# Gather gate one tile later, ten first columns in one load, selections four tiles ahead

## The diff under test

In the loop over the tiles three things differ. GpSimd's wait ahead of each run of five gathers asks for one more summed tile: the first of the preceding run, where it asked for the last of the run before that. VectorE and ScalarE read the ten first columns of a group of ten tiles at the head of the group, in one call, where each read one ahead of every tile. And VectorE makes selections four tiles ahead instead of three, each after the add of the first column instead of before it, so that its own wait for the tile's sum falls away beside that for ScalarE's copy.

```diff
-AHEAD = 3
+AHEAD = 4
...
+        def first_columns(engine, t):
+
+            return nc.values_load_multi_w_load_instructions(q0[0:1, bass.ds(t, UN)], engines=(engine,),
+                                                            min_val=0, max_val=N + 1)[1]
+
...
-                            pool.wait_ge(agg_ok, done(i + k - GS))
+                            pool.wait_ge(agg_ok, done(i + k - GS + 1))
...
+                        firsts = first_columns(mybir.EngineType.DVE, t)
                         for k in range(UN):
-                            r0 = dve.value_load(q0[0:1, bass.ds(t + k, 1)], min_val=0, max_val=N + 1)
-                            dve.wait_ge(agg_ok, done(i + k + 1))
-                            select(t + k + AHEAD, k + AHEAD)
                             dve.wait_ge(edge_ok, done(i + k))
                             dve.sem_inc(dve_tick, 1)
                             dve.wait_ge(ev_ok, done(i + k + 1))
-                            col = agg_t[:, :, bass.ds(r0, 1)]
+                            col = agg_t[:, :, bass.ds(firsts[k], 1)]
                             v.tensor_tensor(col, ps_a[k % GS][:, :, 0:1], col, ALU.add).then_inc(edge_ok, 1)
+                            select(t + k + AHEAD, k + AHEAD)
...
+                    firsts = first_columns(mybir.EngineType.Activation, t)
                     for k in range(UN):
                         i = ib * UN + t
-                        r0 = act.value_load(q0[0:1, bass.ds(t + k, 1)], min_val=0, max_val=N + 1)
                         hold(agg_ok, done(i + k + 1))
                         hold(ev_ok, done(i + k))
-                        a.activation(agg_t[:, :, bass.ds(r0 + 1, P - 1)], ps_a[k % GS][:, :, 1:P], ACT.Copy)\
+                        a.activation(agg_t[:, :, bass.ds(firsts[k] + 1, P - 1)], ps_a[k % GS][:, :, 1:P], ACT.Copy)\
```

## The program it belongs to

```python
def layer(h, params):
    W, b, g, beta = params
    h = h * norm_out
    agg = jax.ops.segment_sum(h[src], dst, num_segments=n)
    agg = agg * norm_in
    out = agg @ W + b
    out = _layer_norm(out, g, beta)
    out = jax.nn.gelu(out, approximate=False)
    return (out, None)
h, _ = jax.lax.scan(layer, features, (Ws, bs, ln_g, ln_b))
return _layernorm(x + h, axis=-1)
```

## Where the time went without the edit

| what | before |
|---|---|
| median of 3 runs | 1516.43 us (1508.31 to 1522.93) |
| the profiled execution, time / span | 1525.21 us / 1523.5 us |
| mean granted TensorE clock | 0.825 |
| TensorE matmuls busy | 1073.5 us, 70% |
| VectorE busy | 881.5 us, 58% |
| GpSimd busy | 843.2 us, 55% |
| ScalarE busy | 528.2 us, 35% |
| tile sums (L1200) busy / idle before them | 369.3 us / 187.0 us |
| tile sums, first and last start | 277.6 us, 1231.1 us |

### One profiled run, no edit

The page is one execution under the profiler, slowest core; times in us unless marked ns, Lnnn a source line. Parts: engine busy times, 40 slices in busy tenths (PEclk is TensorE's granted clock), DMA queues, the critical chain, the costliest instruction groups (busy, mean ns, idle before and its releaser), DMA issues.

```text
span 1523.5 us, 29286 instructions
## 1 busy us (share of the span) xinstructions
PE 1073.5 (70%) x6235; PEld 881.3 (58%) x6235; DVE 881.5 (58%) x2153; ACT 528.2 (35%) x853; POOL 843.2 (55%) x1023
## 2 busy tenths in 40 slices
PE   7865379677796696786786797779957899990000
PEld 7643124565676685676676685668856777870000
DVE  7645578446455464473573375437743347775876
ACT  5332230223333333333333332433334434431445
POOL 1654300545645465466466465556656646666885
PEclk9755559788898898898998898999989999995555
DMA  0960000532714515326227323652265676456998
GB/s 4 351 217 2 2 1 1 174 89 105 213 56 139 164 64 173 111 89 207 74 92 210 116 77 124 185 152 76 89 190 169 192 264 246 176 193 202 308 321 277
DMA packets 98038, 224.52 MB, mean 147 GB/s; under 512 B 14496, under 2 KB 14496, under 8 KB 97968
## 3 DMA queue, kind: packets, MB, share of 16 engines
q0 software_dynamic: 34432, 104.72, 23.4%
q1 hardware_dynamic: 57200, 107.52, 19.6%
q10 hardware_dynamic: 6336, 11.54, 2.1%
HBM read 137.91 MB, written 85.82 MB: 147 GB/s over the span
## 4 chain that ended last, share of the span: by engine, by line
PE 51%; DMA 14%; issue 10%; POOL 9%; DVE 9%; ACT 4%; DVEq 2%; ACTq 1%; POOLq 1%; SPq 0%
PE ps_a L1200 10%; PE ps_y L1220 10%; PE ps_y L1221 9%; PE ps_y L1225 9%; DMA rows<-h_rows,slot 7%; POOL rows L456 4%; POOL rows L507 4%; DMA h_rows<-rows 3%; DMA rows<-h_rows,idx_f 2%; PE ps_a L1115 2%; PE ps_y L1216 2%; DVE agg_t L607 2%; ACT agg_t L958 2%; PE ps_a L1181 2%; DMA w_raw<-in_bs 1%
## 5 line engine op out<-in xcount | busy, mean ns | idle before, releaser
L1200 PE MATMUL ps_a<-sel,rows 128*128 128x128 f32 x2560 | 369.3, 302 | 187.0 <-DMA rows<-h_rows,slot 120.0
L1200 PEld LDWEIGHTS ps_a<-sel,rows 128*128 128x128 f32 x2560 | 338.9, 212 | 218.9 <-issue 215.8
L456 POOL DMA_INDIRECT rows<-h_rows,slot x290 | 277.1, 955 | 158.3 <-issue 118.6
L464 POOL TENSOR_TENSOR s_lo<-agg_t,s_hi 128x512 fp32r<-128x512 f32 x168 | 216.4, 1290 | 239.5 <-ACT s_hi L1000 239.5
L995 ACT ACTIVATE agg_t<-ps_a 128x508 f32 x320 | 190.7, 596 | 391.5 <-PE ps_a L1200 369.0
L789 DVE TENSOR_SCALAR sel<-iota,by_tile 128x128 f32<-128x128 f32 x344 | 124.6, 366 | 287.9 <-PE ps_a L1200 211.7
L1220 PE MATMUL ps_y<-w_hi,s_hi 128*128 128x512 f32 x672 | 269.8, 402 | 8.7 <-ACT s_hi L1000 8.6
L1221 PE MATMUL ps_y<-w_lo,s_hi 128*128 128x512 f32 x672 | 268.6, 400 | 0.0
L1225 PE MATMUL ps_y<-w_hi,s_lo 128*128 128x512 f32 x672 | 185.5, 399 | 0.0
L862 DVE BATCH_NORM_STATS2 small<-ps_y 128x6 f32<-128x512 f32 x168 | 117.3, 698 | 100.2 <-PE ps_y L1225 100.2
L1220 PEld LDWEIGHTS ps_y<-w_hi,s_hi 128*128 128x128 f32 x672 | 130.2, 194 | 39.8 <-issue 12.6
(11 more groups left out here) (210 smaller groups left out, 1257.0 us busy)
## 6 DMA issues: line engine op xcount, KB each, us to landing
h_rows<-rows SPq DMA_DIRECT2D x124, 256.0 KB, 2.0
h_rows<-agg_t SPq DMA_DIRECT2D x1, 20480.0 KB, 59.3
out<-agg_t SPq DMA_DIRECT2D x78, 256.0 KB, 4.4
agg_t<-in_x SPq DMA_DIRECT2D x19, 1024.0 KB, 6.2
h_rows<-rows ACTq DMA_DIRECT2D x44, 256.0 KB, 2.2
w_raw<-in_Ws SPq DMA_DIRECT2D x32, 256.0 KB, 3.6
rows<-h_rows,slot POOLq DMA_INDIRECT x290, 3.7
rows<-in_ln_g SPq DMA_DIRECT2D x8, 256.0 KB, 3.7
```

Source lines behind the costliest of these rows:

```text
L456: g.indirect_dma_start(out=rows[:, k, :], out_offset=None, in_=table[:, :], in_offset=bass.IndirectOffsetOnAxis(ap=slot[:, k:k + 1], axis=0))\
L464: g.tensor_tensor(s_lo[:, k, :, :], agg_t[:, :, bass.ds(c * P, P)], s_hi[:, k, :, :].bitcast(f32), ALU.subtract).then_inc(lo_ok, 1)
L1200: m = mm(ps_a[k % GS][:, b, :], rows[:, k, b * P:(b + 1) * P], sel[:, k % GS, :], start=True, stop=True)
```

## Timing with the edit

The edit cost 3.8% of the run time.

The changed kernel took 1576.8 us (median of 10 runs, 1574.18 to 1579.38) against 1518.69 us for the kernel before on the same chip: a ratio of 1.0384, 95% interval 1.0361 to 1.0407. It is slower by 58 us.

The account below looks back on a forecast made before the run. The prediction took GpSimd's gathers to pace most of each sum stage and VectorE's selections its end. Its terms, -9 (fourth selection), -8 (VectorE's shorter issue) and +4 (later gate), made -13 us: 1503 us, range 1488 to 1524 us.

Parts of the forecast that it names:

- one short load: Heads of groups, VectorE and ScalarE: ten first columns were expected to come in one short load, with no cost booked.
- the register load saved per tile: VectorE's queue: a register load less per tile shortens its issue of 0.78 us, 1 us a layer, 8 us gained.
- The shorter tail: End of each layer's sum stage: VectorE no longer trails TensorE's last sum, 1 us a layer, 8 us gained.
- The fourth selection: TensorE's 4.64 us stop near a layer's end: one more tile, 1.1 us in each of eight layers, 9 us gained.
- the rest of the stage: Most of a layer's sum stage: goes at the pace of GpSimd's gathers, five taking 6.3 us.
- The later gate of the gathers: GpSimd's wait before gathers: mostly opens just in time; delays of 0.1 to 0.3 us in some runs cost 4 us.
- the strongest way to a slower kernel: Gate chains gather runs to preceding sums: 0.5 us in 64 runs, 32 us; 1538 us; chance 0.15 for slower by over 1%.

## Looking back

### Why the prediction was wrong

The forecast was 1503 us, 13 us faster; the kernel became 58 us slower. The main cause is that VectorE reads ten first columns at the head of each group: 4.0 or 5.1 us in one piece, in which it makes no selection, while TensorE has at most four tiles in store, 4.1 to 4.5 us of work where they were measured. Where VectorE has also just split weights, the two add up: 88.9 of TensorE's 105.0 us of waiting for selections (45.9 us before) stand at such heads. With the reads put back to one per tile in both engines, and nothing else changed, the time was 0.9981 of the kernel before (0.9961 to 1.0000); with the reads alone put into the kernel before, it was 1.0451 (1.0421 to 1.0480).

- **The step that failed was the cost of the ten reads.** The prediction took them as "one short load", put nothing against it, and booked 8 us of gain for the register load saved per tile. It is one load, but of 1.1 to 1.2 us in odd groups and 2.3 us in even ones, and ten register operations and ten bounds checks come behind it at 0.275 us each. The profile before had the parts: per tile a load of 0.303 us, register work of 0.190 us and a check of 0.023 us. Only the first was shared. They cost little there, as most fell into waits; VectorE waited 211.7 us for tile sums. Two reads of five in place of one of ten, with the same number of checks, brought the ratio down from 1.0384 to 1.0086, so the length of the piece is what counts.
- **VectorE's is the read that matters.** With ScalarE alone put back to one read per tile the ratio stayed at 1.0371; with VectorE alone put back it was 1.0075. ScalarE's head is shorter, 1.0 or 2.2 us and ten steps of 0.225 us, and the four selections nearly cover it.
- **The shorter tail was right as an event and wrong as a gain.** The prediction booked 8 us because VectorE would no longer trail at a layer's end. In the fourth layer its last add now starts 1.0 us behind TensorE's last sum (655.72 against 654.70 us), where it started 2.4 us behind (635.77 against 633.34 us). But the product stage did not start sooner: from the end of the last sum to the first product it was 3.93 us before (633.34 to 637.27 us) and 3.95 us after (654.70 to 658.65 us), since ScalarE reads the next layer's counts until shortly before (655.14 to 657.3 us after the change), and did so before the change as well. The wait in front of its first copy is now marked as issue, 2.29 us, and no longer as VectorE's add. For this the traces are the only evidence; no run took those reads away.
- **The fourth selection was sized about right at its own place.** One tile less of standing in each of eight layers was booked, 9 us. With the reads back per tile, and the fourth selection, GpSimd's later wait and the new order of select and add kept, the stops behind the last split of weights fell from 38.2 to 27.1 us, and all waits for selections from 45.9 to 30.2 us. No run had the fourth selection alone. 10.8 us of it came back as waits for gathers, which set the pace, as the prediction said of the rest of the stage. What the fourth selection, the order and the later wait bring together is 3 us (0 to 6 us), just at the edge of what the runs resolve, where the prediction's terms for the selection and that wait make 5 us.
- **The later gate of the gathers was not the danger.** That GpSimd's later wait ties each run of gathers to the sums of the run before was named as the strongest way to a slower kernel, with 1538 us, and 4 us were booked. With the old wait and all else as changed, the ratio was 1.0350 (1.0327 to 1.0373) against 1.0384 (1.0361 to 1.0407). Its own price is not settled, and lies between nothing and some 10 us (an estimate from these intervals). The slower side was foreseen with the wrong mechanism and two fifths of the size.

### What to carry to other kernels

Scalar work in an engine's queue cost little in this kernel where it fell into a wait, and much where it was gathered in front of one: before batching it, count what can be shared (here the load) and what stays per value (here the register work and the check), and compare the length of the whole piece with the work that its consumers hold in store. A ring of engines that runs n tiles ahead covers a stop of at most n tiles' time, and a batch that is larger than that stalls the ring at each head, however much instruction time it saves. Count with it what stands right before it in the same queue, here the splitting of the weights. And a wait that goes away brings time only if nothing ends right behind it.

### What the runs showed of the hardware

- The time of one load of several values depends on where the values begin. Loads of ten that begin at value 0, 20, 40 and so on of a layer took 1.07 to 1.22 us on VectorE and 0.99 to 1.01 us on ScalarE; those that begin at 10, 30, 50 and so on took 2.28 to 2.32 us and 2.16 to 2.21 us. This held for all 32 loads of each engine in the changed kernel. Of the loads of five those that begin at 0, 20, 40 and so on took 0.59 to 0.74 us on VectorE, and all others 1.18 to 1.21 us. Why the place matters is open.
- The same register operation takes 183 ns in VectorE's queue and 147 ns in ScalarE's, and the check 23 and 18 ns: ratios of 1.24 and 1.28. The Trainium skill, "Advanced Engine Details and Errata", section "Clock Domains", has VectorE's sequencer at 0.96 GHz and the others at 1.2 GHz, a ratio of 1.25; the trace agrees.
- Stops can cost beyond their length, but need not. With the same 2,560 matmuls the sums were busy for 383.6 us in place of 369.3 us, and the granted clock over the longest sum stage fell from 0.92 to 0.85. Right behind the stop of 4.26 us six tiles took 8.21 us (from 626.02 us) at a mean granted clock of 0.66, a mixture of the two levels of 1.2 and 2.4 GHz. Behind the stop of 2.42 us six tiles took 5.60 us (from 1281.36 us) at a granted clock of 1.00, the level of 2.4 GHz. What part of the 58 us is due to the clock no run separates.
